# A two-way GRU with a mixture of experts beside it: the GRU's candidate state and the sum under its tanh move into a PSUM bank of their own

## The chip, the core and the metric

One core of a Trainium2 chip runs the whole program in one launch. The core has TensorE (matrix products, which read SBUF and write PSUM; PE in the profile, its weight loads PEld), VectorE (DVE), ScalarE (ACT), GpSimd (POOL) and SyncE (SP, which issues the DMAs here). PSUM has eight banks of 512 fp32 columns on 128 partitions. The metric is the device time of a run in microseconds, lower is better.

## The reference

Sixteen images of 224x224 go through a patch embedding and two Swin blocks (3136 tokens of 64 channels each), 32 text tokens are appended (3168 tokens), a two-way GRU with a gate and an output product is added, and then a mixture of eight experts of which two are taken per token:

```python
def step(h, xt):
    gh = h @ w_hh.T + b_hh
    r = jax.nn.sigmoid(xt[:, :H] + gh[:, :H])
    z = jax.nn.sigmoid(xt[:, H:2 * H] + gh[:, H:2 * H])
    n = jnp.tanh(xt[:, 2 * H:] + r * gh[:, 2 * H:])
    h_new = (1.0 - z) * n + z * h
    return (h_new, h_new)
...
for e in range(E):
    h = jax.nn.gelu(tokens @ w1[e] + b1[e], approximate=False)
    y = h @ w2[e] + b2[e]
    out = out + combine[:, e:e + 1] * y
```

H is 64. The GRU runs over the 3168 tokens of each image, forwards and backwards; each step needs the one before it.

## The kernel before

`swin` and `prepare` (lines 42 to 808) make the tokens and their normalised halves; the change does not touch them. `recur` (line 849) does the rest. It walks 3168 steps of the recurrence, both directions stacked on the 128 partitions (two times 64 channels) and 16 images as columns. Eight steps are a block (T8), two blocks an iteration of 16 steps, so there are 198 iterations. From iteration 100 on (FIRST) both directions have passed the middle and the experts' work on a tile of 256 columns (TW) can be done beside the recurrence: `mixture` issues its pieces after given steps of an iteration, by the table AT_GATE ... AT_OUT of lines 828 to 835, taken modulo 16. A tile is spread over some four iterations. The program order of every engine is thereby written out by hand: `recurrence(i, j)` and then `mixture(i, odd, j)` for each step j of 16, with a semaphore for each hand-over.

One step of the recurrence is this chain:

- ScalarE: tanh of both gates from the PSUM bank G, into `rz` (L1249), then `omz`, (1-z)/2 (L1251).
- VectorE: a scan makes the sum under the candidate's tanh, `pre_n`, from `rz` and G (L1380).
- VectorE: z*h rounded to fp16, `zh1` (L1386), in fp32, `zh` (L1387), and their difference `zh2` (L1389).
- ScalarE: the tanh of `pre_n` gives `n_` (L1253).
- VectorE: `n_` times `omz` as fp16, `zn1` (L1391), as fp32, `zn` (L1392), the difference `zn2` (L1394), and the new state `h` (L1397).
- TensorE (`state`, L1092): 18 products add the four fp16 pieces into G for the next step: six of `zh1`, three of `zh2`, six of `zn1`, three of `zn2`. The last lets ScalarE start the next step.

`n_` and `pre_n` lie in SBUF. Ahead of those 18 products TensorE is given, in each step, some of what the next block needs in the other G bank: one product of 512 columns that sets the biases (`set_biases`, L1084) before step 0 of a block, and nine input projections of 128 columns (L1087) spread over steps 1 to 7 by the table PROJ_AT.

For each tile and each pair of experts p, TensorE makes the up products (L1193 to L1199; six of 256 columns, contraction over 64 rows, into the banks U0 and U1) after steps 15, 3, 7 and 11 of an iteration, and behind them spreads the pair's two rows of routing weights over the partitions: two products of 256 columns from `sel16` and `cs` (48 rows each) into the bank W (L1202). ScalarE takes the gelu from U (L1312), VectorE multiplies it with the spread weights from W (L1484), and TensorE adds the down products into Y (L1225).

The eight banks are G0, G1, A, B, W, Y, U0 and U1: all are in use.

Of the kernel before, what the change touches and what calls it, by code (L numbers as in the profile page):

```python
# [11 lines left out]
F16 = mybir.dt.float16  # L12
# [804 lines left out]
NE = 8  # L817
# [31 lines left out]
def recur(nc, consts, hist, wih, whh, gvec, xparts, gru_w, out_w, router, wexp, b2w, sel_c, mvec, low_c, rank_c, resid, out):  # L849
# [5 lines left out]
    with ExitStack() as ctx:  # L855
# [26 lines left out]
        rz, pre_n = sb("rz", [128, 2, B, 2]), sb("pre_n", [128, B, 2])  # L882
        n_, omz, zh, zn = (sb(k, [128, B]) for k in ("n", "omz", "zh", "zn"))
# [10 lines left out]
        sel16 = mb("sel16", [48, NP, 2, 128], F16)  # L894
# [15 lines left out]
        cs = [mb(f"cs{u}", [48, TW], F16) for u in (0, 1)]  # L910
# [6 lines left out]
        A_, B_, W, Y = (bank("m_" + k) for k in "ABWY")  # L917
        U = [bank("m_U0"), bank("m_U1")]

# [147 lines left out]
        PROJ_AT = [range(0), range(0, 1), range(1, 2), range(2, 3), range(3, 4), range(4, 5), range(5, 7), range(7, 9)]  # L1067

        @block.tensor
        def _(pe):  # L1070
# [13 lines left out]
            def set_biases(u):  # L1084
                mm(G[u][:], bias_w[:], bias_at[:], start=True)
# [18 lines left out]
            set_biases(0)  # L1104
# [4 lines left out]
            def recurrence(i, jj):  # L1109
# [4 lines left out]
                if more and j == 0:  # L1114
                    set_biases(1 - u)
                if more and j == 1:
                    pe.wait_ge(x_loaded[1 - u], (i + 1 + u) * 64)
# [19 lines left out]
            def mixture(i, odd, j):  # L1137
# [48 lines left out]
                for p in range(NP):  # L1186
                    n = due(i, AT_UP[p], j)
                    if n is not None:
                        par = parity(AT_UP[p], odd)
                        if p == 0:  # L1190
                            pe.wait_ge(on["halved"], n + 1)
                            pe.wait_ge(on["comb_split"], n + 1)
                        if p or not (isinstance(n, int) and n == 0):  # L1193
                            pe.wait_ge(on["gelu_done"], n * NE + 2 * p)
                        for k, (w, v) in enumerate(((w_up1, xn1), (w_up2, xn1), (w_up1, xn2))):
                            for a in (0, 1):
                                last = mm(U[a][:, 0:TW], w[half[a], p].rearrange("p e c -> p (e c)"), v[par][half[a], :],
                                          start=k == 0, stop=k == 2)
                        last.then_inc(on["up_done"], 1)  # L1199
                        if p or not (isinstance(n, int) and n == 0):  # L1200
                            pe.wait_ge(on["weighted"], n * NE + 2 * p)
                        for a in (0, 1):  # L1202
                            last = mm(W[:, TW * a:TW * a + TW], sel16[:, p, a, :], cs[par][:])
                        last.then_inc(on["spread"], 1)
# [9 lines left out]
                if n is not None:  # L1214
# [3 lines left out]
                    mm(Y[:, 0:TW], bw1[:], cs[parity(AT_B2, odd)][:], stop=False)  # L1218
                    mm(Y[:, 0:TW], bw2[:], cs[parity(AT_B2, odd)][:], start=False, stop=False)
# [20 lines left out]
        def _(act):  # L1240
# [4 lines left out]
            def recurrence(i, jj):  # L1245
# [7 lines left out]
                A(n_[:], pre_n[:, :, 1], ACT.Tanh, scale=unscale).then_inc(n_ready, 1)  # L1253

            def mixture(i, odd, j):
# [44 lines left out]
                if n is not None:  # L1300
                    act.wait_ge(on["comb_t"], n + 1)
                    if not (isinstance(n, int) and n < 2):
                        act.wait_ge(on["spread"], (n - 1) * NP)
                    A(cs[parity(AT_CT, odd)][0:2 * NE], B_[0:2 * NE, 0:TW], ACT.Copy, scale=HSCALE).then_inc(on["comb_kept"], 1)
                for p in range(NP):
                    for a in (0, 1):
                        n = due(i, AT_UP[p] + WEIGH[a], j)
                        if n is not None:
                            act.wait_ge(on["up_done"], n * NP + p + 1)
# [16 lines left out]
        def _(dve):  # L1326
# [47 lines left out]
            def recurrence(i, jj):  # L1374
# [5 lines left out]
                V.tensor_tensor_scan(pre_n[:].rearrange("p b e -> p (b e)"), rz[:, 0].rearrange("p b e -> p (b e)"),  # L1380
# [10 lines left out]
                V.tensor_tensor(zn1[:], n_[:], omz[:], ALU.mult).then_inc(zn1_ready, 1)  # L1391
                V.tensor_tensor(zn[:], n_[:], omz[:], ALU.mult).then_inc(zn_ready, 1)  # L1392
# [38 lines left out]
            def mixture(i, odd, j):  # L1431
# [44 lines left out]
                for p in range(NP):  # L1476
                    for a in (0, 1):
                        n = due(i, AT_UP[p] + WEIGH[a], j)
                        if n is not None:
                            dve.wait_ge(on["spread"], n * NP + p + 1)  # L1480
# [3 lines left out]
                            V.tensor_tensor(hm[a][:], hg[a][:], W[:, TW * a:TW * a + TW], ALU.mult).then_inc(on["weighted"], 1)  # L1484
# [262 lines left out]
```

## Time and profile before

| what | value |
|---|---|
| median of 3 runs | 8719.31 us (8711.42 to 8726.1) |
| the profiled execution: its own time | 8705.27 us |
| its span | 8703.5 us |
| PE / PEld busy | 7363.5 us (85%) / 4696.4 us (54%) |
| DVE busy | 6226.3 us (72%) |
| ACT busy | 5207.4 us (60%) |
| POOL busy | 2730.0 us (31%) |
| mean granted TensorE clock | 0.742 of full speed |

The profile is one execution of the program, recorded by the chip. "Busy" is the time in which an engine had an instruction running. Matmuls are pipelined and the end of each is modelled by the profiler, so that a PE that reads as busy can still be waiting: starts are measured, ends are not. The span has three parts: swin and prepare up to about 3489.7 us, the recurrence alone up to about 5970 us ("first stretch" below), and the recurrence with the mixture beside it ("second stretch"), up to the end. The granted clock is 1 at 2.4 GHz and 0.5 at 1.2 GHz.

### The profile page before, as it was taken

To read this page: it belongs to the slowest core of one execution; us is meant where nothing else is said; L and a number is where in the kernel's file an instruction comes from. 1 tells how busy PE (TensorE), PEld (TensorE's weight loads), DVE (VectorE), ACT (ScalarE), POOL (GpSimd) and SP (SyncE) were. 2 spreads that over 40 slices of the span, in tenths; PEclk is the share of its full clock that TensorE was granted. 3 is DMA by queue.
4 is the path that set the end of the run, shared out by engine and by line. 5 is a ranking of instruction groups with operands and counts; after the bars stand their busy time and mean duration, and the time that the engine had idled before them with its cause. 6 is when DMAs were issued, how large, how long until landed. Compare 5 with 4: busy or idle time off the path is not lost.

```text
span 8703.5 us, 306365 instructions
## 1 busy us (share of the span) xinstructions
PE 7363.5 (85%) x109333; PEld 4696.4 (54%) x109333; DVE 6226.3 (72%) x30668; ACT 5207.4 (60%) x15592; POOL 2730.0 (31%) x3800
## 2 busy tenths in 40 slices
PE   7888888788888843777777777778999999999999
PEld 4555555455555511444444444445666666666665
DVE  6777777677777755666666666666777777777776
ACT  5777777677777754444444444444555555565555
POOL 4555555455555500000000000001444444444443
PEclk9999999999999965555555555555777777777776
DMA  0000000000000034000000000000111111111111
GB/s 22 12 12 12 12 13 12 16 18 20 20 18 20 19 114 129 14 11 10 11 11 10 11 10 11 11 11 21 29 29 29 29 29 29 29 29 29 29 29 24
DMA packets 610241, 208.48 MB, mean 24 GB/s; under 512 B 426976, under 2 KB 609424, under 8 KB 609696
## 3 DMA queue, kind: packets, MB, share of 16 engines
q1 hardware_dynamic: 609824, 202.09, 9.3%
q8 instruction: 363, 5.95, 0.3%
q14 instruction: 54, 0.44, 0.0%
HBM read 98.30 MB, written 103.55 MB: 23 GB/s over the span
## 4 chain that ended last, share of the span: by engine, by line
PE 46%; DVE 7%; ACT 4%; issue 2%; DMA 0%; POOL 0%; SPq 0%; DVEq 0%; ACTq 0%; POOLq 0%
PE g_G L1072 33%; DVE g_pre_n L1380 5%; PE m_Y L1139 5%; PE m_A L1139 4%; ACT g_rz L1249 4%; PE m_U L1139 3%; DVE g_zh L1386 2%; PE m_W L1139 1%; DVE m_hm L1484 0%; ACT m_hg L1312 0%; DVE g_zh L1389 0%; DVE g_zh L1387 0%; PE m_B L1139 0%; DMA g_ident<-consts 0%; DMA m_rv<-hist 0%
## 5 line engine op out<-in xcount | busy, mean ns | idle before, releaser
L1072 PE MATMUL g_G<-g_zh,g_wz 128*128 128x16 f16 (+1 forms) x28503 | 1626.3, 182 | 642.6 <-DVE g_zh L1386 605.7
L1072 PEld LDWEIGHTS g_G<-g_zh,g_wz 128*128 128x128 f16 x28503 | 1271.2, 107 | 1471.5 <-DVE g_zh L1386 1273.4
L1249 ACT ACTIVATE g_rz<-g_G 128x32 f32<-128x32 f32 x3168 | 631.5, 199 | 2318.9 <-PE g_G L1072 2318.9
L1072 PE MATMUL g_G<-g_zn,g_wh 128*128 128x16 f16 (+1 forms) x28503 | 1590.4, 180 | 0.1
L1380 DVE TENSOR_TENSOR_SCAN g_pre_n<-g_rz,g_G 128x32 f32<-128x32 f32 x3168 | 698.8, 221 | 1233.7 <-ACT g_rz L1249 1181.1
L1072 PEld LDWEIGHTS g_G<-g_zn,g_wh 128*128 128x128 f16 x28503 | 1175.9, 104 | 153.1 <-DVE g_zn L1391 0.2
L484 POOL TENSOR_TENSOR s<-s,mx 128x784 f32<-128x784 f32 x512 | 865.8, 1691 | 944.4 <-DVE mx L568 915.8
L1251 ACT ACTIVATE g_omz<-g_rz,g_half_s 128x16 f32<-128x16 f32 x3168 | 974.7, 308 | 103.3
L1554 POOL TENSOR_TENSOR m_dif<-m_fw,m_rv 128x256 f32<-128x256 f32 x99 | 71.5, 722 | 3047.1 <-DVE g_h L1397 3047.0
L1072 PE MATMUL g_G<-g_x,g_wi 128*128 128x128 f16 x3564 | 932.4, 315 | 0.0
L491 POOL TENSOR_TENSOR pn<-ex,rc 128x784 f32<-128x784 f32 x512 | 770.4, 1505 | 467.8 <-DVE rc L576 467.8
L574 DVE TENSOR_REDUCE sm<-ex 128x16 f32<-128x784 f32 x512 | 493.1, 963 | 408.1 <-ACT ex L404 408.1
L1253 ACT ACTIVATE g_n<-g_pre_n 128x16 f32<-128x16 f32 x3168 | 683.3, 216 | 7.6 <-DVE g_pre_n L1380 7.4
L260 PE MATMUL T<-ident,pn 128*128 128x128 f32 x4096 | 656.3, 283 | 17.1 <-ACT pt L412 4.7
L260 PEld LDWEIGHTS T<-ident,pn 128*128 128x128 f32 x4096 | 450.7, 141 | 395.0 <-issue 322.3
L1394 DVE TENSOR_TENSOR g_zn<-g_zn 128x16 f16<-128x16 f32 x3168 | 554.9, 175 | 108.0
L1389 DVE TENSOR_TENSOR g_zh<-g_zh 128x16 f16<-128x16 f32 x3168 | 554.4, 175 | 108.1
L412 ACT ACTIVATE pt<-T 128x392 f32<-128x392 f32 x1024 | 515.3, 503 | 177.7 <-PE T L260 174.5
L1391 DVE TENSOR_TENSOR g_zn<-g_n,g_omz 128x16 f16<-128x16 f32 x3168 | 556.2, 176 | 0.2 <-ACT g_n L1253 0.2
L1072 PEld LDWEIGHTS g_G<-g_x,g_wi 128*128 128x128 f16 x3564 | 352.7, 114 | 360.7 <-issue 338.4
L1387 DVE SCALAR_TENSOR_TENSOR g_zh<-g_rz,g_h 128x16 f32<-128x16 f32 x3168 | 538.5, 170 | 0.0
L1397 DVE SCALAR_TENSOR_TENSOR g_h<-g_zh,g_zn 128x16 f32<-128x16 f32 x3168 | 534.9, 169 | 0.0
(234 smaller groups left out, 13766.5 us busy)
## 6 DMA issues: line engine op xcount, KB each, us to landing
hist<-g_h SPq DMA_DIRECT2D x396, 64.0 KB, 2.0
m_res<-resid SPq DMA_DIRECT2D x198, 64.0 KB, 1.9
m_rv<-hist SPq DMA_DIRECT2D x396, 32.0 KB, 2.1
m_fw<-hist SPq DMA_DIRECT2D x396, 32.0 KB, 2.0
out<-m_y SPq DMA_DIRECT2D x198, 64.0 KB, 1.6
tok<-xo SPq DMA_DIRECT2D x64, 196.0 KB, 2.0
b_x<-tok SPq DMA_DIRECT2D x56, 224.0 KB, 3.1
resid<-b_res SPq DMA_DIRECT2D x56, 224.0 KB, 2.0
```

Source lines behind the costliest of these rows:

```text
L260: last = nc.tensor.transpose(T[:, j * 128:(j + 1) * 128], pn[(k - AV_LAG) % R][:, at:at + 2, :].rearrange("p h k -> p (h k)"), ident[:])
L484: TT(s2[k % R][:], s1[k % R][:], mx[k % R][:].unsqueeze(2).broadcast_to([128, HW, WT]), ALU.subtract).then_inc(shifted, 1)
L491: TT(pn[i][:, :, 0:WT], ex[i][:], rc[i][:].unsqueeze(2).broadcast_to([128, HW, WT]), ALU.mult).then_inc(probs, 1)
L1072: return nc.tensor.matmul(dst, a, b, start=start, stop=True, skip_group_check=True)
L1139: return nc.tensor.matmul(dst, a, b, start=start, stop=stop, skip_group_check=True)
L1249: A(rz[:, :, :, 1], RZ[u][:, :, j, :], ACT.Tanh, scale=0.5 * unscale).then_inc(rz_ready, 1)
L1251: A(omz[:], rz[:, 1, :, 1], ACT.Identity, scale=-0.5 * HSCALE, bias=half_s[:])
L1253: A(n_[:], pre_n[:, :, 1], ACT.Tanh, scale=unscale).then_inc(n_ready, 1)
L1380: V.tensor_tensor_scan(pre_n[:].rearrange("p b e -> p (b e)"), rz[:, 0].rearrange("p b e -> p (b e)"), NX[u][:, j].rearrange("p b e -> p ( ...
L1389: V.tensor_tensor(zh2[:], zh[:], zh1[:], ALU.subtract).then_inc(zh2_ready, 1)
L1391: V.tensor_tensor(zn1[:], n_[:], omz[:], ALU.mult).then_inc(zn1_ready, 1)
L1394: V.tensor_tensor(zn2[:], zn[:], zn1[:], ALU.subtract).then_inc(zn2_ready, 1)
```

## The change

Three edits, all in `recur`. `n_` and `pre_n` go from SBUF into a PSUM bank of their own, `g_N`. The bank that this takes is W's: the spreads are now written into the upper halves of U0 and U1. For that, the up products of a pair wait for the last use of the spreads before (`weighted`) as well as for the gelus, each spread has its own semaphore count, and ScalarE starts a gelu only when its half's spread is there, not when the up products are. `sel16` and `cs` are padded from 48 to 128 rows with zeros, so that the spreads use the whole array. And the bias product of 512 columns becomes two of 256, before steps 0 and 1 of a block; the projections start at step 2, two of them at step 4.

```diff
-        rz, pre_n = sb("rz", [128, 2, B, 2]), sb("pre_n", [128, B, 2])
-        n_, omz, zh, zn = (sb(k, [128, B]) for k in ("n", "omz", "zh", "zn"))
+        rz = sb("rz", [128, 2, B, 2])
+        omz, zh, zn = (sb(k, [128, B]) for k in ("omz", "zh", "zn"))
...
-        sel16 = mb("sel16", [48, NP, 2, 128], F16)
+        sel16 = mb("sel16", [128, NP, 2, 128], F16)
...
-        cs = [mb(f"cs{u}", [48, TW], F16) for u in (0, 1)]
+        cs = [mb(f"cs{u}", [128, TW], F16) for u in (0, 1)]
...
-        A_, B_, W, Y = (bank("m_" + k) for k in "ABWY")
+        N_ = bank("g_N")
+        n_, pre_n = N_[:, 0:B], N_[:, B:3 * B].rearrange("p (b e) -> p b e", e=2)
+        A_, B_, Y = (bank("m_" + k) for k in "ABY")
         U = [bank("m_U0"), bank("m_U1")]
+        W = [u[:, TW:2 * TW] for u in U]
...
-        PROJ_AT = [range(0), range(0, 1), range(1, 2), range(2, 3), range(3, 4), range(4, 5), range(5, 7), range(7, 9)]
+        PROJ_AT = [range(0), range(0), range(0, 1), range(1, 2), range(2, 4), range(4, 5), range(5, 7), range(7, 9)]
...
-            def set_biases(u):
-                mm(G[u][:], bias_w[:], bias_at[:], start=True)
+            def set_biases(u, q):
+                mm(G[u][:, 256 * q:256 * q + 256], bias_w[:], bias_at[:, 256 * q:256 * q + 256], start=q == 0)
...
-                if more and j == 0:
-                    set_biases(1 - u)
-                if more and j == 1:
+                if more and j < 2:
+                    set_biases(1 - u, j)
+                if more and j == 2:
                     pe.wait_ge(x_loaded[1 - u], (i + 1 + u) * 64)
...
                         if p or not (isinstance(n, int) and n == 0):
                             pe.wait_ge(on["gelu_done"], n * NE + 2 * p)
+                            pe.wait_ge(on["weighted"], n * NE + 2 * p)
...
-                        if p or not (isinstance(n, int) and n == 0):
-                            pe.wait_ge(on["weighted"], n * NE + 2 * p)
                         for a in (0, 1):
-                            last = mm(W[:, TW * a:TW * a + TW], sel16[:, p, a, :], cs[par][:])
-                        last.then_inc(on["spread"], 1)
+                            mm(W[a], sel16[:, p, a, :], cs[par][:]).then_inc(on["spread"], 1)
...
-                            act.wait_ge(on["up_done"], n * NP + p + 1)
+                            act.wait_ge(on["spread"], n * NE + 2 * p + a + 1)
...
-                V.tensor_tensor_scan(pre_n[:].rearrange("p b e -> p (b e)"), rz[:, 0].rearrange("p b e -> p (b e)"),
+                V.tensor_tensor_scan(N_[:, B:3 * B], rz[:, 0].rearrange("p b e -> p (b e)"),
...
-                V.tensor_tensor(zn1[:], n_[:], omz[:], ALU.mult).then_inc(zn1_ready, 1)
-                V.tensor_tensor(zn[:], n_[:], omz[:], ALU.mult).then_inc(zn_ready, 1)
+                V.tensor_tensor(zn1[:], n_, omz[:], ALU.mult).then_inc(zn1_ready, 1)
+                V.tensor_tensor(zn[:], n_, omz[:], ALU.mult).then_inc(zn_ready, 1)
...
-                            dve.wait_ge(on["spread"], n * NP + p + 1)
+                            dve.wait_ge(on["spread"], n * NE + 2 * p + a + 1)
...
-                            V.tensor_tensor(hm[a][:], hg[a][:], W[:, TW * a:TW * a + TW], ALU.mult).then_inc(on["weighted"], 1)
+                            V.tensor_tensor(hm[a][:], hg[a][:], W[a], ALU.mult).then_inc(on["weighted"], 1)
```

Each row of the program order below is a group of like instructions with the line that issues them, what they write and read, their size, and what the first of them waits for.

TensorE before, from the up products of a tile's first pair to the 18 state products of step 0 of the next iteration:

```order
L1139 MATMUL m_U<-m_xn_1,m_w_up 128x256 [waits m_gelu_done,m_comb_split,m_halved]
L1139 MATMUL m_U<-m_xn_1,m_w_up 128x256 x5
L1139 MATMUL m_W<-m_cs,m_sel 128x256 [waits m_weighted]
L1139 MATMUL m_W<-m_cs,m_sel 128x256
L958 UNCONDITIONAL_BRANCH
L958 BRANCH_PREFETCH_HINT
L1072 MATMUL g_G<-g_bias_at,g_bias_w 128x512
L1125 ISA
L1072 MATMUL g_G<-g_zh,g_wz 128x32 [waits g_zh1_ready]
```

The same place with the change:

```order
L1145 MATMUL m_U<-m_xn_1,m_w_up 128x256 [waits m_gelu_done,m_weighted,m_comb_split,m_halved]
L1145 MATMUL m_U<-m_xn_1,m_w_up 128x256 x5
L1145 MATMUL m_U<-m_cs,m_sel 128x256 x2
L961 UNCONDITIONAL_BRANCH
L961 BRANCH_PREFETCH_HINT
L1075 MATMUL g_G<-g_bias_at,g_bias_w 128x256
L1131 ISA
L1075 MATMUL g_G<-g_zh,g_wz 128x32 [waits g_zh1_ready]
```

The bias product ahead of the state products has half its columns, and the wait for `weighted` stands ahead of the up products in place of ahead of the spreads.

TensorE before, from the up products of the second pair (after step 3) to the state products of step 4:

```order
L1139 MATMUL m_U<-m_xn_1,m_w_up 128x256 [waits m_gelu_done]
L1139 MATMUL m_U<-m_xn_1,m_w_up 128x256 x5
L1139 MATMUL m_W<-m_cs,m_sel 128x256 [waits m_weighted]
L1139 MATMUL m_W<-m_cs,m_sel 128x256
L1072 MATMUL g_G<-g_x,g_wi 128x2x8x8
L1125 REGISTER_ALU
L1072 MATMUL g_G<-g_zh,g_wz 128x32 [waits g_zh1_ready]
```

The same place with the change:

```order
L1145 MATMUL m_U<-m_xn_1,m_w_up 128x256 [waits m_weighted,m_gelu_done]
L1145 MATMUL m_U<-m_xn_1,m_w_up 128x256 x5
L1145 MATMUL m_U<-m_cs,m_sel 128x256 x2
L1075 MATMUL g_G<-g_x,g_wi 128x2x8x8 x2
L1131 REGISTER_ALU
L1075 MATMUL g_G<-g_zh,g_wz 128x32 [waits g_zh1_ready]
```

Here the step has two projections ahead of its state products, where it had one. The order on VectorE and ScalarE is the same as before.

## Rows read from the trace of the kernel before

**Rows 1.** The page: shares of the chain that ended last, by engine.

```profile
PE 46%; DVE 7%; ACT 4%; issue 2%; DMA 0%; POOL 0%; SPq 0%; DVEq 0%; ACTq 0%; POOLq 0%
```

**Rows 2.** Groups by form, ScalarE, first stretch: count | busy us, mean ns | idle.

```profile
L1253 ACT ACTIVATE g_n<-g_pre_n 128x16 f32<-128x16 f32 x1584 | 341.2, 215 | 0.0
L1249 ACT ACTIVATE g_rz<-g_G 128x32 f32<-128x32 f32 x1584 | 315.2, 199 | 1351.9 <-PE g_G L1072 1351.9
```

**Rows 3.** Timeline of one step: ScalarE's, then VectorE's; start us, us.

```profile
4001.68 0.20 ACT L1249 ACTIVATE g_rz<-g_G 128x32 f32<-128x32 f32 x1 [0.85 <-PE g_G L1072]
...
4002.16 0.22 ACT L1253 ACTIVATE g_n<-g_pre_n 128x16 f32<-128x16 f32 x1
4003.23 0.20 ACT L1249 ACTIVATE g_rz<-g_G 128x32 f32<-128x32 f32 x1 [0.85 <-PE g_G L1072]
...
4001.91 0.22 DVE L1380 TENSOR_TENSOR_SCAN g_pre_n<-g_rz,g_G 128x32 f32<-128x32 f32 x1 [0.49 <-ACT g_rz L1249]
4002.05 0.15 DVE L1386 SCALAR_TENSOR_TENSOR g_zh<-g_rz,g_h 128x16 f16<-128x16 f32 x1
4002.12 0.17 DVE L1387 SCALAR_TENSOR_TENSOR g_zh<-g_rz,g_h 128x16 f32<-128x16 f32 x1
4002.32 0.18 DVE L1389 TENSOR_TENSOR g_zh<-g_zh 128x16 f16<-128x16 f32 x1
4002.41 0.18 DVE L1391 TENSOR_TENSOR g_zn<-g_n,g_omz 128x16 f16<-128x16 f32 x1
...
4002.71 0.18 DVE L1394 TENSOR_TENSOR g_zn<-g_zn 128x16 f16<-128x16 f32 x1
```

**Rows 4.** Timeline of TensorE's weight loads in that step, the last nine.

```profile
4002.64 0.24 PEld L1072 LDWEIGHTS g_G<-g_zn,g_wh 128*128 128x128 f16 x6
...
4002.94 0.16 PEld L1072 LDWEIGHTS g_G<-g_zn,g_wh 128*128 128x128 f16 x3
```

**Rows 5.** Timeline of a later step in which n is early: ScalarE, VectorE.

```profile
6034.45 0.22 ACT L1253 ACTIVATE g_n<-g_pre_n 128x16 f32<-128x16 f32 x1
...
6034.75 0.17 DVE L1389 TENSOR_TENSOR g_zh<-g_zh 128x16 f16<-128x16 f32 x1
6034.84 0.17 DVE L1391 TENSOR_TENSOR g_zn<-g_n,g_omz 128x16 f16<-128x16 f32 x1
...
6035.13 0.17 DVE L1394 TENSOR_TENSOR g_zn<-g_zn 128x16 f16<-128x16 f32 x1
```

**Rows 6.** Groups by form, second stretch, VectorE then ScalarE.

```profile
L1484 DVE TENSOR_TENSOR m_hm<-m_hg,m_W 128x256 f32<-128x256 f32 x728 | 304.0, 418 | 14.7
...
L1475 DVE SCALAR_TENSOR_TENSOR m_base<-m_xn,m_h 128x256 f32<-128x256 f32 x91 | 38.0, 418 | 0.0
...
L1298 ACT ACTIVATE m_wide_rs<-m_guess 128x256 f32<-128x256 f32 x91 | 36.2, 398 | 0.0
...
L1292 ACT ACTIVATE m_cen<-m_B 128x256 f32<-128x256 f32 x91 | 33.3, 366 | 0.0
```

**Rows 7.** Windows: stretches, two iterations, a part (us, busy, granted clock, DMA).

```profile
3489.70:5939.60 2449.90, 1849.29 (x30493) 1218.43 (x30493) 1570.37 (x12672) 1058.25 (x4752) 0.00 (x0) 0.50 0.06 11
6074.60:8558.50 2483.90, 2453.82 (x34582) 1718.82 (x34584) 1952.04 (x13104) 1488.35 (x6007) 1010.08 (x2549) 0.71 0.12 29
6811.40:6838.80 27.40, 27.15 (x382) 19.14 (x380) 21.33 (x144) 16.34 (x66) 11.09 (x28) 0.69 0.12 29
6838.80:6865.70 26.90, 26.65 (x382) 18.64 (x384) 21.42 (x144) 16.40 (x67) 10.57 (x29) 0.75 0.12 29
6825.10:6835.30 10.20, 9.95 (x165) 7.04 (x163) 8.49 (x55) 6.21 (x25) 3.35 (x6) 1.00 0.15 35
```

**Rows 8.** Timeline of the weight loads where a new iteration begins, cold.

```profile
6839.13 0.36 PEld L1139 LDWEIGHTS m_W<-m_cs,m_sel 48*128 48x128 f16 x2
6839.55 0.15 PEld L1072 LDWEIGHTS g_G<-g_bias_at,g_bias_w 64*128 64x128 f16 x1
6840.32 0.32 PEld L1072 LDWEIGHTS g_G<-g_zh,g_wz 128*128 128x128 f16 x9 [0.62 <-issue]
```

More of the change, by code:

```diff
@@ L1103, in _ @@
             pe.wait_ge(x_loaded[0], 64)
-            set_biases(0)
+            for q in (0, 1):
+                set_biases(0, q)
             for i in range(len(PROJ)):
@@ L1217, in mixture @@
                         pe.wait_ge(on["done"], n)
-                    mm(Y[:, 0:TW], bw1[:], cs[parity(AT_B2, odd)][:], stop=False)
-                    mm(Y[:, 0:TW], bw2[:], cs[parity(AT_B2, odd)][:], start=False, stop=False)
+                    mm(Y[:, 0:TW], bw1[:], cs[parity(AT_B2, odd)][0:48], stop=False)
+                    mm(Y[:, 0:TW], bw2[:], cs[parity(AT_B2, odd)][0:48], start=False, stop=False)
                 for p in range(NP):
@@ L1252, in recurrence @@
                 act.wait_ge(pre_n_ready, s + 1)
-                A(n_[:], pre_n[:, :, 1], ACT.Tanh, scale=unscale).then_inc(n_ready, 1)
+                A(n_, pre_n[:, :, 1], ACT.Tanh, scale=unscale).then_inc(n_ready, 1)
             def mixture(i, odd, j):
@@ L1302, in mixture @@
                     if not (isinstance(n, int) and n < 2):
-                        act.wait_ge(on["spread"], (n - 1) * NP)
+                        act.wait_ge(on["spread"], (n - 1) * NE)
                     A(cs[parity(AT_CT, odd)][0:2 * NE], B_[0:2 * NE, 0:TW], ACT.Copy, scale=HSCALE).then_inc(on["comb_kept"], 1)
```

## The prediction, made before the changed kernel ran

> **What bounds the kernel now.** I read the chain of waits first, then the stretches, then single steps in the timeline. The chain puts 46% of the span on TensorE and little on the others [rows 1]. That would make the 18 state products the thing to shorten. But the ends of matmuls are modelled, so I went to the starts. The recurrence alone is the plain case: 1584 steps in 2449.9 us [rows 2, 7], so 1.547 us each, at the 1.2 GHz level throughout.
>
> One such step [rows 3]: the gates' tanh starts at 4001.68, the scan at 4001.91, n's tanh at 4002.16 and ends at 4002.38, zn1 starts at 4002.41, zn behind it, zn2 at 4002.71 and ends at 4002.89, and the next gates' tanh starts at 4003.23. TensorE loads the six weights for zn1 from 4002.64 (after those of zh) and the three for zn2 only from 4002.94 [rows 4], 0.05 us after zn2's end. The first six are over by 4002.88, so TensorE waits at least 0.06 us before zn2's products. The step is bounded by latency: gates' tanh, scan, n's tanh, zn1, zn, zn2, three products. TensorE's columns don't count here, nor does a 512-column bias product, which at 1.2 GHz takes 0.43 us and fits in: zn2's loads are over at 4003.10, and the next zh1, which like this one ends 0.52 us after its gates' tanh (4002.05 + 0.15), at 4003.75.
>
> So n's tanh and its operands are on the path of every such step, and the change touches exactly them. But there is a second way to zn1. VectorE takes its instructions in order, and ahead of zn1 stands zh2, which started at 4002.32, 0.03 us after zh's end (4002.12 + 0.17). zn1 followed it after 0.09 us [rows 3]. In a later step, n's tanh was over at 6034.67, long before zn1 could start; and zn1 again started 0.09 us after zh2 [rows 5]. So zn1 starts now about when the order of VectorE lets it start in any case. That caps the gain.
>
> **Part 1: n and its sum in PSUM.** Three terms.
>
> ScalarE, reading. Copy-like activations of 256 elements take 366 ns from PSUM and 398 ns from SBUF [rows 6]: 32 ns less. The gates' tanh (32 elements, from PSUM) takes 199 ns and n's (16 elements, from SBUF) 215 [rows 2], which agrees. I take 32 ns off n's tanh. Its writing to PSUM is in no row; the nearest is the reading, so between 32 ns less and 32 ns more; I take 0.
>
> VectorE, reading n from PSUM. A product with one operand in PSUM takes 418 ns for 256 elements, the same as one with all its operands in SBUF, 418 [rows 6]. I take 0, with 32 ns per instruction (ScalarE's difference, the other way round) as the upper end. The scan's writing to PSUM shows nowhere either: 0, with ends of -32 and +32.
>
> What of this reaches the step? n would be ready 32 ns sooner, but zn1 waits for its turn behind zh2. Two things change. zn1 starts when its turn comes and not when n arrives, and zn, behind an instruction that did not wait, follows a little closer. From zh2's start to zn2's start is 0.39 us where n is waited for [rows 3] and 0.38 us where it is early [rows 5]; two more steps of each kind in the trace read the same. The hundredths leave 0 to 20 ns; the unrounded stamps of these same instructions give 392 and 380, so I take 12 ns. Behind zn2 nothing changes: its products follow by 0.05 us, and TensorE, with its 0.06 us to spare, doesn't become the bound. As long as the scan's writing takes no more than some 25 ns above what the tanh's writing saves, the 12 ns hold; they don't get larger if ScalarE saves more.
>
> Sum for the first stretch: 1584 x 0.012 = 19.0 us.
>
> The Trainium skill speaks against this part. "Perfetto Trace Analysis", section "Optimizing Scalar/DVE Operations", gives a data access overhead of about 60 ns for VectorE on SBUF and 125 on PSUM, and for ScalarE 93 on SBUF and 51 on PSUM. For ScalarE the 32 ns above agree in sign; for VectorE our equal 418 ns do not. By the page zn1 and zn would each cost up to 65 ns more, which is the rival "VectorE pays" below with a larger price. "ScalarE: Activation LUTs", section "Step-by-step: what each stage is for", says that writing to PSUM is the quicker way too; no run here shows it, and by the cap it would add nothing.
>
> **Part 2: bias in two, projections moved.** In the first stretch nothing comes of it: steps with the 512-column product, with one projection and with two are all inside the mean of 1.547 us and none waits for TensorE. In the second stretch the mean iteration is 2483.9 us / 91 = 27.30 us, 1.706 us a step, at a mean granted clock of 0.71 [rows 7]. Some steps there are bound by TensorE. At the iteration's start, with the clock at 0.5, the spreads' loads start at 6839.13, the bias product's at 6839.55, and the state products' only at 6840.32, with 0.62 us ahead of them in which no load ran and nothing was waited for [rows 8]: TensorE was still streaming.
>
> Halving the bias product there saves 256 columns, 0.213 us at 1.2 GHz. Against it: behind the 64-row bias product the 128-row load came about 0.12 us late (0.77 us from load to load, less a spread's second half of 0.22 us and 512 columns, 0.43 us) [rows 8]. The padded spreads are 128 rows between 64-row up products and a 64-row bias, so I charge two more such changes, 0.10 each (0 to 0.12). Net for step 0: -0.01 us. Before step 4, after the second pair's up products, stands one projection more: +0.107 us at 1.2 GHz. Steps 8 and 12 run at 2.4 GHz and have the room. The other half of the bias, before step 1, follows only the two small products of b2: hidden. The gelu waits for its spread, some 0.2 us later in cold steps; it ends about 1 us ahead of the next gates' tanh there, and is hidden. Part 1 gives 12 ns in the six or seven steps that are still bound by latency, -0.08 us. Sum per iteration: -0.01 + 0.107 - 0.08 = +0.02 us, or +2 us over the stretch; ends of -0.2 and +0.3 us (-20 and +30 us).
>
> And I expect the stretch to give even less. An iteration with a short part at 2.4 GHz (mean 0.69) takes 27.4 us, one with a long part (0.75) 26.9 us [rows 7]. In the first of them it is at 2.4 GHz for the 10.2 us from 6825.1, and the mean of 27.30 lies between the two kinds. If an iteration ends sooner, the next rise may fall later in its program, and more of it runs at 1.2 GHz; then small savings and costs are taken back by the clock. I put 0 for this stretch.
>
> **Part 3: more rows in the spreads.** The time of a product goes by its columns in the rows I have; 48 or 128 rows cost the same. It could matter to the clock, see below.
>
> Sum: -19 us, and 0.4 us for the few half-filled iterations at the start of the second stretch. The profiled execution had 8705.3 us (span 8703.5), 14 us under the median; 8705.3 - 19.4 = 8685.9, and by the median 8719.3 - 19.4 = 8699.9, or 8700 us.
>
> **The rivals.**
>
> *No gain.* The scan's writing to PSUM costs 32 ns, and n arrives when it did: 8719 us. For it: no row shows the write. Against it: ScalarE's 32 ns are themselves measured.
>
> *VectorE pays for PSUM: slower.* zn1 and zn read n from PSUM, both on the path. If each costs ScalarE's difference of 32 ns, a step is 64 - 12 = 52 ns longer, 82 us in the first stretch and 8 steps x 96 x 0.052 = 40 us in the second: 8841 us. The point from which it turns the sign is 6 ns per instruction. Against it: the equal 418 ns [rows 6].
>
> *The whole saving arrives.* If something lets zn1 pass or zh2 comes sooner, 32 ns x 1584 = 51 us, and up to twice that with the write's 32 ns: 8668 to 8618 us. Against it stands VectorE's order [rows 3, 5].
>
> *The clock.* The padded spreads keep more of the array busy, and in the iterations of a longer fast part (0.75) the time is 0.5 us less [rows 7]. If the fast part is long in every iteration, 96 x 0.5 = 48 us, with the 19: 8652 us. For it: two kinds of iteration follow each other with the same program, so little decides between them. Against it: the give and take above.
>
> **How the numbers follow.** Forecast 0.50 (its own range 8690 to 8708), no gain 0.17, VectorE pays 0.15, whole saving 0.07, clock 0.11. A measurement of this kernel tells some 0.2%, 17 us, from no change; the forecast is just beyond it. Faster by more than that: 0.32 of the forecast's 0.50, and both of 0.07 and 0.11: 0.50. Within: 0.18 of the forecast, 0.15 of no gain: 0.33. Slower: 0.15 and 0.02 of no gain: 0.17. The range leaves out the whole saving, most of the clock's gain beyond 50 us and the upper two thirds of "VectorE pays": 8655 to 8735 us.
>
> **What would show it.** In the profile after, the first stretch takes 2431 us for 1584 steps (1.535 us each). n's tanh reads about 184 ns (215 now); if it reads 150, ScalarE's write saves too, with the same step. zn1 starts 0.09 us after zh2 and the n tanh ends over 0.04 us ahead of it; zh2 to zn2 is 0.38 us. zn1 and zn stay at 175 and 168 ns. The second stretch keeps 27.3 us per iteration. The prediction is wrong if zn1 or zn get longer or start further apart, if a step takes below 1.53 us, or if the granted clock of the second stretch leaves 0.69 to 0.73.

## The result and the profile after

The changed kernel took 8626.72 us (median of 4 runs, 8624.62 to 8630.89), the kernel before 8720.01 in the same runs (8711.42 to 8726.1): ratio 0.9896, 95% interval 0.9883 to 0.9908. The prediction was 8700 with a range of 8655 to 8735: faster, as forecast, but by 93 us and not by 19.

The profiled executions (spans 8703.5 and 8623.3 us) differ by 80.2 us. Both stretches first, the recurrence alone and then 95 iterations of the stretch with the experts' work (iterations 100 to 194, the same for every kernel below). The columns are the window, its length, busy us of PE, PEld, DVE, ACT and POOL, granted clock (a share of 2.4 GHz), share and GB/s of DMA. Before (its first stretch is in [rows 7]):

```profile
5969.52:8558.49 2588.97, 2546.49 (x35938) 1786.64 (x35939) 2025.97 (x13644) 1542.20 (x6238) 1042.59 (x2624) 0.71 0.12 29
```

After:

```profile
3492.53:5921.46 2428.93, 1835.48 (x30691) 1216.37 (x30690) 1549.94 (x12672) 1000.03 (x4753) 0.00 (x0) 0.50 0.06 11
5951.11:8473.71 2522.60, 2480.93 (x36126) 1673.69 (x36126) 2051.53 (x13644) 1532.00 (x6238) 1052.32 (x2624) 0.81 0.13 30
```

The first stretch lost 21.0 us; its clock is 0.50 as before. The 95 iterations lost 66.4 us (27.25 us each before and 26.55 after), and there the granted clock went from 0.71 to 0.81. The rest, start and end, is 7.2 us longer. The chain of waits shows none of this; its shares by engine are those of [rows 1], POOLq and ACTq swapped:

```profile
PE 46%; DVE 7%; ACT 4%; issue 2%; DMA 0%; POOL 0%; SPq 0%; DVEq 0%; POOLq 0%; ACTq 0%
```

**The first stretch.** Groups by form, count | busy us, mean ns | idle, for [rows 2]; ScalarE, then VectorE:

```profile
L1253 ACT ACTIVATE g_rz<-g_G 128x32 f32<-128x32 f32 x1585 | 317.0, 200 | 1390.2 <-PE g_G L1075 1390.2
L1257 ACT ACTIVATE g_N<-g_N 128x16 f32<-128x16 f32 x1584 | 266.1, 168 | 0.0
...
L1384 DVE TENSOR_TENSOR_SCAN g_N<-g_rz,g_G 128x32 f32<-128x32 f32 x1584 | 362.7, 229 | 772.9 <-ACT g_rz L1253 772.9
L1395 DVE TENSOR_TENSOR g_zn<-g_N,g_omz 128x16 f16<-128x16 f32 x1584 | 265.7, 168 | 0.0
L1396 DVE TENSOR_TENSOR g_zn<-g_N,g_omz 128x16 f32<-128x16 f32 x1584 | 260.9, 165 | 0.0
```

and VectorE's in the kernel before:

```profile
L1380 DVE TENSOR_TENSOR_SCAN g_pre_n<-g_rz,g_G 128x32 f32<-128x32 f32 x1584 | 349.4, 221 | 773.4 <-ACT g_rz L1249 773.4
L1391 DVE TENSOR_TENSOR g_zn<-g_n,g_omz 128x16 f16<-128x16 f32 x1584 | 277.7, 175 | 0.0
...
L1392 DVE TENSOR_TENSOR g_zn<-g_n,g_omz 128x16 f32<-128x16 f32 x1584 | 267.0, 169 | 0.0
```

n's tanh fell from 215 to 168 ns, the scan rose from 221 to 229, zn1 and zn fell from 175 and 169 to 168 and 165. One step in the timeline (start us, us), which answers to [rows 3]:

```profile
4259.32 0.20 ACT L1253 ACTIVATE g_rz<-g_G 128x32 f32<-128x32 f32 x1 [0.87 <-PE g_G L1075]
...
4259.82 0.17 ACT L1257 ACTIVATE g_N<-g_N 128x16 f32<-128x16 f32 x1
...
4259.97 0.18 DVE L1393 TENSOR_TENSOR g_zh<-g_zh 128x16 f16<-128x16 f32 x1
4260.06 0.17 DVE L1395 TENSOR_TENSOR g_zn<-g_N,g_omz 128x16 f16<-128x16 f32 x1
...
4260.34 0.18 DVE L1398 TENSOR_TENSOR g_zn<-g_zn 128x16 f16<-128x16 f32 x1
...
4260.86 0.20 ACT L1253 ACTIVATE g_rz<-g_G 128x32 f32<-128x32 f32 x1 [0.87 <-PE g_G L1075]
```

n is there at 4259.99 and zn1 starts at 4260.06, 0.09 us behind zh2: it waits for its turn now, and 0.07 us lie idle between n and its first reader. Over the 1584 steps zn1 starts 733 ns after the gates' tanh in both kernels; zn follows it after 84 ns in place of 93, and zn2 starts 12 ns sooner (1016 against 1028).

**The second stretch.** One iteration of before and the part of it at 2.4 GHz; then three iterations of after in a row, and the part at 2.4 GHz in the second of them:

```profile
7084.40:7111.88 27.48, 27.23 (x382) 19.15 (x382) 21.33 (x144) 16.37 (x66) 11.15 (x29) 0.69 0.12 29
7098.20:7108.50 10.30, 10.05 (x166) 7.13 (x164) 8.44 (x55) 6.32 (x26) 3.43 (x6) 1.00 0.16 37
```

```profile
7065.95:7092.13 26.18, 25.67 (x384) 17.86 (x386) 21.64 (x145) 16.36 (x67) 11.24 (x29) 0.84 0.13 30
7092.13:7118.62 26.49, 26.29 (x382) 17.37 (x380) 21.58 (x144) 16.23 (x66) 11.07 (x29) 0.82 0.13 30
7118.62:7145.30 26.68, 26.43 (x382) 17.77 (x383) 21.96 (x145) 16.29 (x67) 11.26 (x29) 0.82 0.13 30
...
7100.93:7118.03 17.10, 16.94 (x261) 11.26 (x257) 15.08 (x97) 11.19 (x45) 6.00 (x11) 1.00 0.11 25
```

Before, the clock rose 13.8 us after the iteration began, late in step 7. After, it rises 8.8 us in, late in step 4. Over the 95 iterations it rose in step 7 in 89 of them before; after, in steps 4, 5 and 6 in 20, 36 and 36. Counting a step as run at 2.4 GHz when its mean granted clock is over 0.75, step 6 is so in 82% of the iterations (none before), step 7 in 98% (2% before) and step 15 in 56% (20% before). From one start of the gates' tanh to the next, step 6 went from 1.84 to 1.59 us, step 7 from 1.99 to 1.67 and step 15 from 1.94 to 1.66: 0.84 us of an iteration. Other steps gave some of it back: step 0 +0.06, step 4 +0.10, step 8 +0.11, step 12 +0.07.

### The profile page after: what moved, and what is told of

It is laid out like the page before. It is cut to its first block, busy times and chain, and to the rows that moved or that the text cites. A ratio compares the mean times of both kernels' runs of the same rounds, so it can differ in the third digit from the quotient of the medians.

```text
span 8623.3 us, 307873 instructions
## 1 busy us (share of the span) xinstructions
PE 7287.9 (85%) x109729; PEld 4576.7 (53%) x109729; DVE 6231.3 (72%) x30668; ACT 5139.2 (60%) x15592; POOL 2741.9 (32%) x3800
## 4 chain that ended last, share of the span: by engine, by line
PE 46%; DVE 7%; ACT 4%; issue 2%; DMA 0%; POOL 0%; SPq 0%; DVEq 0%; POOLq 0%; ACTq 0%
PE g_G L1075 33%; DVE g_N L1384 5%; PE m_U L1145 5%; ACT g_rz L1253 4%; PE m_Y L1145 4%; PE m_A L1145 4%; DVE g_zh L1390 2%; PE m_B L1182 0%; PE m_B L1214 0%; DVE m_hm L1488 0%; DVE g_zh L1393 0%; DVE g_zh L1391 0%; ACT m_hg L1316 0%; PE m_B L1145 0%; DMA g_ident<-consts 0%
## 5 line engine op out<-in xcount | busy, mean ns | idle before, releaser
L1075 PE MATMUL g_G<-g_zh,g_wz 128*128 128x16 f16 (+1 forms) x28503 | 1607.9, 180 | 630.7 <-DVE g_zh L1390 613.2
L1075 PEld LDWEIGHTS g_G<-g_zh,g_wz 128*128 128x128 f16 x28503 | 1220.5, 104 | 1456.6 <-DVE g_zh L1390 1269.8
L1384 DVE TENSOR_TENSOR_SCAN g_N<-g_rz,g_G 128x32 f32<-128x32 f32 x3168 | 724.8, 229 | 1069.0 <-ACT g_rz L1253 985.2
L1075 PE MATMUL g_G<-g_x,g_wi 128*128 128x128 f16 x3564 | 817.3, 301 | 0.0
L1390 DVE SCALAR_TENSOR_TENSOR g_zh<-g_rz,g_h 128x16 f16<-128x16 f32 x3168 | 565.1, 178 | 3.1
L1257 ACT ACTIVATE g_N<-g_N 128x16 f32<-128x16 f32 x3168 | 532.2, 168 | 7.2 <-DVE g_N L1384 7.1
L1395 DVE TENSOR_TENSOR g_zn<-g_N,g_omz 128x16 f16<-128x16 f32 x3168 | 530.6, 167 | 0.0
```

What stands on the lines that cost most here:

```text
L1075: return nc.tensor.matmul(dst, a, b, start=start, stop=True, skip_group_check=True)
L1384: V.tensor_tensor_scan(N_[:, B:3 * B], rz[:, 0].rearrange("p b e -> p (b e)"), NX[u][:, j].rearrange("p b e -> p (b e)"), 0.0, ALU.mult, A ...
L1390: V.scalar_tensor_tensor(halves(zh1[:]), z, 1.0, before, ALU.add, ALU.mult).then_inc(zh1_ready, 1)
```

## The experiments

Three causes stood to choose from for the 0.70 us an iteration that the forecast did not have: the 128-row spreads ("Rows"), the halved bias with the moved projections ("Moves"), and the shorter steps through n in PSUM ("Short steps"). Each kernel ran three rounds beside the kernel before; "iteration" and "clock" are of the 95 iterations in its profiled run, "step" is of the first stretch. A letter alone, as (c), is short for the label that begins with it.

| kernel | median us | ratio to before, 95% | step, us | iteration, us | clock |
|---|---|---|---|---|---|
| before | 8709 to 8720 | | 1.547 | 27.25 | 0.71 |
| changed kernel | 8626.7 | 0.9896 (0.9883-0.9908) | 1.533 | 26.55 | 0.81 |
| a_whole_bias | 8637.9 | 0.9912 (0.9895-0.9928) | 1.533 | 26.65 | 0.81 |
| b_n_in_sbuf | 8679.5 | 0.9963 (0.9948-0.9977) | 1.547 | 26.85 | 0.79 |
| c_rows | 8703.7 | 0.9989 (0.9980-0.9999) | 1.550 | 27.13 | 0.76 |
| d_split | 8714.9 | 1.0004 (0.9995-1.0014) | 1.547 | 27.25 | 0.71 |
| i_rows_split | 8665.0 | 0.9943 (0.9926-0.9960) | 1.547 | 26.75 | 0.80 |
| l_72_rows | 8690.4 | 0.9976 (0.9966-0.9985) | 1.533 | 27.24 | 0.72 |
| g_full_rows | 8608.0 | 0.9878 (0.9861-0.9894) | 1.533 | 26.41 | 0.81 |
| e_order | 8439.3 | 0.9686 (0.9670-0.9702) | 1.500 | 25.21 | 0.85 |
| f_order_before | 8706.5 | 0.9999 (0.9990-1.0009) | 1.547 | 27.21 | 0.68 |
| k_order_rows_split | 8548.4 | 0.9819 (0.9803-0.9835) | 1.547 | 25.61 | 0.85 |
| j_order_72 | 8478.7 | 0.9734 (0.9718-0.9750) | 1.500 | 25.62 | 0.79 |
| h_both | 8457.5 | 0.9718 (0.9702-0.9734) | 1.500 | 25.11 | 0.85 |

**a_whole_bias.** The changed kernel, bias whole again:

```diff
-PROJ_AT = [range(0), range(0), range(0, 1), range(1, 2), range(2, 4), ...
+PROJ_AT = [range(0), range(0, 1), range(1, 2), range(2, 3), range(3, 4), ...
...
-mm(G[u][:, 256 * q:256 * q + 256], bias_w[:], bias_at[:, 256 * q:256 * q + 256], start=q == 0)
+mm(G[u][:], bias_w[:], bias_at[:], start=True)
```

> The changed kernel, with the bias in one 512-column product again and the projections in their old places. Three theories for the 70 us that the second stretch gained against the forecast (27.30 to 26.58 us an iteration). Rows: the 128-row spreads raise the granted clock; then this kernel keeps the gain, second stretch within 0.2 us an iteration of the changed kernel's 26.58, total 8607 to 8647 us. Moves: halving the bias and moving the projections brought it; then the second stretch goes back to about 27.2 us an iteration, total about 8690. Short steps: n in PSUM brought it; total as under Rows. The first stretch stays at 1.533 us a step under all three.

8637.9 us: 11 more than the changed kernel, with intervals that overlap, and the same clock. The gain does not need the moves where n is in PSUM. (With n in SBUF they matter: see i_rows_split.)

**b_n_in_sbuf.** The changed kernel with one line undone:

```diff
-N_ = bank("g_N")
+N_ = sb("N", [128, 512])
```

> The changed kernel, with n and its sum back in SBUF. Rows: the first stretch goes back to 1.547 us a step (+21 us), the second keeps its early rise of the clock and loses at most 0.1 us an iteration (+0 to +10 us); total 8648 to 8660 us. Moves: the same. Short steps: both gains go; total about 8718.

8679.5, between the theories. The first stretch is back at 1.547 us a step, the 21 us that all three had. The second keeps a clock of 0.79, but an iteration is 0.30 us longer, 28 us over the 95: n in PSUM is worth more there than the 0.1 us that "Rows" allowed, and less than all of it.

**c_rows.** The kernel before with the padding alone (the products of b2, which read `cs` too, keep their 48 rows):

```diff
-sel16 = mb("sel16", [48, NP, 2, 128], F16)
+sel16 = mb("sel16", [128, NP, 2, 128], F16)
...
-cs = [mb(f"cs{u}", [48, TW], F16) for u in (0, 1)]
+cs = [mb(f"cs{u}", [128, TW], F16) for u in (0, 1)]
```

> The kernel before, with the spreads' operands padded from 48 to 128 rows and nothing else. Rows: first stretch unchanged at 1.547 us a step; in the second the granted clock rises from 0.71 to about 0.8, 26.5 to 26.9 us an iteration, total 8650 to 8680 us. Moves or Short steps: no difference, 8719 (or some 10 to 15 us slower, for two more changes of row count around each pair's spreads at 0.10 us each).

The clock rose to 0.76, in steps 6 and 7 above all (step 6 from 1.84 to 1.56 us). Yet the total is only 0.1% better: step 0 became 0.28 us longer (2.16 to 2.39 us where it ran at 1.2 GHz) and step 8 0.10 us. "Rows" is right on the clock and wrong on the sum. (Its first stretch reads 1.550 us a step, 5 us more in all, in this one profile; i_rows_split with the same rows has 1.547. This is left open.)

In step 8 the trace shows two things. TensorE's loads for the state products start 0.21 us later (0.97 against 0.76 us after the gates' tanh, medians), behind two more changes of tile size. But zn2 comes late too, by 0.06 us, and the step's last loads by 0.08. On VectorE, zh1 took 150 ns before and takes 223 here; in the changed kernel, with the same 128-row spreads, it takes 283. GpSimd and VectorE around step 8, before and in the changed kernel (start us, us):

```profile
7098.33 0.72 POOL L1607 TENSOR_TENSOR m_gate<-m_gate,m_dif 128x256 f32<-128x256 f32 x1
...
7099.25 0.15 DVE L1386 SCALAR_TENSOR_TENSOR g_zh<-g_rz,g_h 128x16 f16<-128x16 f32 x1
```

```profile
7105.92 0.72 POOL L1611 TENSOR_TENSOR m_gate<-m_gate,m_dif 128x256 f32<-128x256 f32 x1
...
7106.39 0.28 DVE L1390 SCALAR_TENSOR_TENSOR g_zh<-g_rz,g_h 128x16 f16<-128x16 f32 x1
```

Before, GpSimd's product ended 0.20 us before zh1 began. With step 7 shorter it still runs when zh1 begins, and zh1 ends 0.03 us after it: so in the changed kernel here, and in the medians of c, b and e_order too. That GpSimd's product makes zh1 longer is read from these rows; no run moves it alone.

**d_split.** The kernel before with the inverse of a's diff alone.

> The kernel before, with the bias in two products and the projections moved, nothing else. Rows or Short steps: within 20 us of 8719. Moves: second stretch at a granted clock near 0.8 and some 0.6 us less an iteration, total about 8660 us. The first stretch stays at 1.547 us a step in any case.

No difference and no change of the clock. Step 0 lost 0.21 us where it ran at 1.2 GHz (2.16 to 1.96), step 4 grew by 0.10. Over all 95 iterations step 0 lost 0.15 us, and steps 4, 7 and 15 grew by 0.10, 0.03 and 0.01, so that the iteration stayed at 27.25 us.

**i_rows_split.** The kernel before with the diffs of c and d together.

> The kernel before with the 128-row spreads, the bias in two and the projections moved; n, its sum and the spreads' bank as before. It separates the edits' sum (c_rows 8704, d_split 8715, before 8712) from b_n_in_sbuf's 8680, which has the spreads in the up products' banks too. If the edits help each other because what the split takes from step 0 lets the clock's rise come in time, this one has b_n_in_sbuf's second stretch (26.85 us an iteration, clock 0.79) and 8680 us. If they add, 27.13 us an iteration and 8706. If the gain of b_n_in_sbuf is from the spreads' new bank and the two semaphores, likewise 8706.

8665 us. The two edits alone are worth -8 and +3 us, together -48: they don't add. So the moves, worth about 11 us where n is in PSUM (a), are worth some 39 on top of the rows where it is in SBUF. The gain needs neither the new bank of the spreads nor the semaphores; with them (b) it is 8679.5, 0.1 us an iteration more, at intervals that overlap. What b pays there was not followed further.

**l_72_rows.** The changed kernel, the operands of the spreads 72 rows high (added rows are zero in every case):

```diff
-sel16 = mb("sel16", [128, NP, 2, 128], F16)
+sel16 = mb("sel16", [72, NP, 2, 128], F16)
...
-cs = [mb(f"cs{u}", [128, TW], F16) for u in (0, 1)]
+cs = [mb(f"cs{u}", [72, TW], F16) for u in (0, 1)]
```

> The changed kernel with the spreads' operands of 72 rows in place of 128: more than half of the rows, so the same change of tile size around them, but 24 zero rows more than before in place of 80. If it is the rows that stream that raise the clock: the granted clock of the second stretch falls from 0.81 towards 0.71 to 0.75 and the iteration goes from 26.55 to 27.0 to 27.3 us, total 8665 to 8700. If it is anything else in the change (order, banks, shorter steps): 0.81, 26.55 us and 8627 as the changed kernel. First stretch 1.533 us a step.

```profile
5952.36:8540.01 2587.65, 2562.55 (x36128) 1738.41 (x36129) 2038.19 (x13644) 1529.86 (x6237) 1047.99 (x2624) 0.72 0.12 29
```

The granted clock falls from 0.81 to 0.72 and the iteration goes to 27.24 us. Instructions, order and banks are those of the changed kernel. So 56 rows of zeros in eight products an iteration are worth 0.68 us an iteration, 64 us in all: on this kernel it is the rows of the spreads that raise the clock.

The same kernel prices the change of tile size. TensorE's loads (start, us) where an iteration begins at 1.2 GHz, in d_split (48 rows) and in l_72_rows:

```profile
7063.22 0.34 PEld L1142 LDWEIGHTS m_U<-m_xn,m_w_up 64*128 64x128 f16 x6
7063.62 0.36 PEld L1142 LDWEIGHTS m_W<-m_cs,m_sel 48*128 48x128 f16 x2
7064.05 0.15 PEld L1072 LDWEIGHTS g_G<-g_bias_at,g_bias_w 64*128 64x128 f16 x1
7064.61 0.32 PEld L1072 LDWEIGHTS g_G<-g_zh,g_wz 128*128 128x128 f16 x9 [0.41 <-issue]
```

```profile
7065.09 0.35 PEld L1145 LDWEIGHTS m_U<-m_xn,m_w_up 64*128 64x128 f16 x6
7065.84 0.13 PEld L1145 LDWEIGHTS m_U<-m_cs,m_sel 72*128 72x128 f16 x2 [0.41 <-issue]
7066.38 0.10 PEld L1075 LDWEIGHTS g_G<-g_bias_at,g_bias_w 64*128 64x128 f16 x1 [0.41 <-issue]
7066.70 0.19 PEld L1075 LDWEIGHTS g_G<-g_zh,g_wz 128*128 128x128 f16 x4 [0.22 <-issue]
```

From the up products' load to the state products' it is 1.39 us with 48 rows and 1.61 with 72: 0.22 us for two changes between a 64-row and a 128-row tile. The Trainium skill names a cause, without a price: "TensorEngine Tiling (Array Packing)", section "Key Properties", says that changing the tiling mode drains TensorE. These rows agree, at 0.11 us a change.

**g_full_rows.** The changed kernel, with the bias and b2 products on 128 rows too:

```diff
-bias_w, bias_at = sb("bias_w", [64, 128], F16), sb("bias_at", [64, 512], F16)
+bias_w, bias_at = sb("bias_w", [128, 128], F16), sb("bias_at", [128, 512], F16)
...
-bw1, bw2 = mb("bw1", [48, 128], F16), mb("bw2", [48, 128], F16)
+bw1, bw2 = mb("bw1", [128, 128], F16), mb("bw2", [128, 128], F16)
```

> The changed kernel with the bias products' and the two products of b2 on 128 rows as well (the added rows are zero). Rows theory: no loss, and the load behind the bias no longer comes 0.1 us late, so step 0 of the second stretch gets 0.1 to 0.2 us shorter and the clock is at least 0.81; 26.3 to 26.5 us an iteration, total 8605 to 8625. If the padding did nothing to the clock and only the change of tile size counts: the same 0.1 to 0.2 us without a change of the clock, 8610 to 8620. If the rival holds that more rows cost in themselves: above 8627. First stretch unchanged at 1.533 us a step.

8608 us, 26.41 us an iteration; step 0 went from 2.11 to 1.93 us and the clock stayed: the late load went, as both held. No sign that more rows cost in themselves.

Two things more are in this profile. The clock stayed (0.81) although nearly as many zero elements were added as between 72 and 128 rows in the spreads: 64 rows on 1024 columns of bias and 80 on 512 of b2, 106,000 an iteration, against 56 rows on 2048 columns, 115,000. So zero rows raised the clock in the spreads and not here, on a base that already had 0.81; why was not tested. And step 8 stayed too, 1.63 us against 1.65, although here it has two changes of tile size less and its state products' loads start 0.71 us after the gates' tanh, ahead of the 0.76 of before: zh1 takes 282 ns, as in the changed kernel. So the tile size is not what step 8 pays.

The intervals of this kernel and the changed one overlap a little, so the total by itself would not prove a gain.

**e_order.** The changed kernel with another order on TensorE and VectorE:

```diff
-pe.wait_ge(zh2_ready, s + 1)
-state(zh2, wz1, None, *to)
 pe.wait_ge(zn1_ready, s + 1)
 state(zn1, wh1, wh2, *to)
+pe.wait_ge(zh2_ready, s + 1)
+state(zh2, wz1, None, *to)
...
-dve.wait_ge(zh_ready, s + 1)
-V.tensor_tensor(zh2[:], zh[:], zh1[:], ALU.subtract).then_inc(zh2_ready, 1)
...
+dve.wait_ge(zh_ready, s + 1)
+V.tensor_tensor(zh2[:], zh[:], zh1[:], ALU.subtract).then_inc(zh2_ready, 1)
```

On VectorE zh2 now stands behind zn1 and zn, ahead of zn2.

> The changed kernel with VectorE doing zh2 behind zn, not ahead of zn1, and TensorE taking zn1's six products ahead of zh2's three. In the changed kernel n's tanh ends at 664 ns after the gates' tanh starts and zn1 starts only at 733, 0.09 us behind zh2. If the order of VectorE is what caps the gain, zn1 starts when n arrives, about 35 ns sooner; the first stretch goes from 1.533 to about 1.50 us a step (-49 us) and total to about 8560 to 8585. If what bounds the step then is zn2, now behind zh2 on VectorE too, or TensorE, the step gains under 10 ns and the total stays within 15 us of 8627.

8439.3 us, 187 below the changed kernel. Its step:

```profile
4240.10 0.17 ACT L1257 ACTIVATE g_N<-g_N 128x16 f32<-128x16 f32 x1
...
4240.30 0.17 DVE L1393 TENSOR_TENSOR g_zn<-g_N,g_omz 128x16 f16<-128x16 f32 x1
4240.39 0.17 DVE L1394 TENSOR_TENSOR g_zn<-g_N,g_omz 128x16 f32<-128x16 f32 x1
4240.47 0.17 DVE L1396 TENSOR_TENSOR g_zh<-g_zh 128x16 f16<-128x16 f32 x1
4240.59 0.17 DVE L1398 TENSOR_TENSOR g_zn<-g_zn 128x16 f16<-128x16 f32 x1
```

zn1 starts 0.03 us after n, and the first stretch takes 1.500 us a step, 52.9 us less: the cap was the order (TensorE's was changed with VectorE's, so that it would not wait for zh2 first). The second lost 1.35 us an iteration, 128 us over the 95, which no theory had: the clock went on to 0.85, step 0 lost 0.26 us, and steps 2, 7, 8, 9, 12 and 13 lost 0.10 to 0.18 us each.

**f_order_before.** The same reorder on the kernel before.

> The kernel before with the same reorder as e_order (zh2 behind zn on VectorE, zn1's products ahead of zh2's on TensorE). There n's tanh ended only 0.03 us ahead of zn1's start, so zn1 waited for n and not for its turn. If e_order gained because the order was the cap that n's earlier arrival ran into, the reorder alone gives almost nothing here: 1.54 to 1.55 us a step in the first stretch, total within 25 us of 8712. If the reorder shortens a step by itself, whatever n does, it takes 0.03 us off here too: 1.513 us a step, total about 8620 or below.

No difference, 1.547 us a step: where n comes late the order costs nothing.

```profile
5975.58:8560.79 2585.21, 2518.57 (x35938) 1789.17 (x35939) 1938.77 (x13644) 1546.15 (x6237) 1047.56 (x2624) 0.68 0.12 29
```

In the second stretch steps 2, 9, 12 and 13 got 0.06 to 0.08 us shorter (step 12: 1.596 to 1.534), and the granted clock fell from 0.71 to 0.68; steps 0 and 15, now cold in nearly every iteration, took back 0.20 us. The rise of the clock came in step 8 in 90 of the iterations, where it had come in step 7. This is the give-and-take of the forecast, and here it holds.

**k_order_rows_split.** i_rows_split with the same reorder.

> i_rows_split with the same reorder, n in SBUF. Same question where the clock already rises early: if the reorder needs n to come early, within 25 us of i_rows_split's 8665 and 1.547 us a step; if not, about 8570 and 1.513.

```profile
5973.42:8405.91 2432.49, 2358.68 (x36128) 1626.87 (x36129) 1978.68 (x13644) 1528.45 (x6238) 1046.70 (x2624) 0.85 0.13 31
```

8548.4 against i's 8665.0: both theories wrong. The first stretch gained nothing, as the one said; the second lost 1.15 us an iteration, the clock going from 0.80 to 0.85 and step 15 at 2.4 GHz in 97% of the iterations. The edit that is worth nothing on the kernel before is worth 117 us here.

**j_order_72.** e_order with l's diff.

> e_order with spreads of 72 rows in place of 128. First stretch 1.500 us a step. The two ways to the clock are told apart in the second stretch: if the rows are needed whatever the length of a step, the granted clock falls from 0.85 towards 0.72 and the iteration from 25.2 us towards 26.8, total about 8560 to 8600. If the shorter steps by themselves leave little enough idle time, the clock keeps 0.82 or more and the total is within 30 us of 8439.

8478.7 us, between the two: the clock fell to 0.79, not to 0.72, and the rows are worth 39 us here. Both ways exist: denser steps raise the clock without the rows (0.79 against l's 0.72), and rows raise it further.

**h_both.** e_order with g's diff.

> e_order with the bias products' and b2's products on 128 rows too: the two changes that gained over the changed kernel (8608 and 8439 against 8627), together. If both hold, step 0 loses another 0.1 to 0.2 us: 8415 to 8430 us, first stretch 1.500 us a step. If the clock is already up at step 0 in most iterations and the 0.1 us of a late load is all there was, 8425 to 8440.

8457.5 us, above both forecasts, its runs from 8429.3 to 8473.7 with mean clocks of 0.785 to 0.770 over the span: the same program does not always get the same clock. Whether the padding of the bias adds to e_order is not settled; e_order, 8433.3 to 8441.6, is the fastest kernel found with a steady time.

## Why the prediction missed

**The step that failed** is the last of part 2: "then small savings and costs are taken back by the clock. I put 0 for this stretch." In its place the 95 iterations got shorter by 0.70 us each, at a granted clock of 0.81. The prediction's own sign of being wrong, a granted clock outside 0.69 to 0.73, came. What the text held to be a rule of this stretch is one of two things that the clock does. The same reorder is taken back on the kernel before, where the clock rises in step 7 (f: clock 0.71 to 0.68, 0 us), and multiplied on a kernel where it mostly rises in step 5 or 6 (k: 0.80 to 0.85, -117 us). That the place of the rise decides fits both, but no run moves it alone. Part 3 put the rows of the spreads at nothing in time, and the forecast at nothing in clock; on the changed kernel they are worth 64 us (l).

**The rival named the clock** is what happened, by its own mechanism, the padded rows: with 72 rows the clock is 0.72 again (l). Its chance of 0.11 was too small, and its size, 96 x 0.5 us, was bounded by the better of the two kinds of iteration seen before (26.9 us at 0.75 [rows 7]); after, the mean is 26.55 at 0.81, a kind that the trace of before did not have. The sum with the first stretch gave 8652; measured 8626.7. But the rows alone are worth 8 us (c): they pay 0.22 us at step 0 for changes of tile size, and 0.10 at step 8, where zh1 takes longer beside GpSimd. With the halved bias, which takes 0.21 us from step 0, it is 48 us (i), and n in PSUM adds 28 us in the 95 iterations over b. Why rows and split together give more than their sum is read only from the step means: in c step 15 ran at 2.4 GHz in 15% of the iterations and step 1 in 7%, in i in 44 and 45%. What makes the clock rise sooner there was not isolated.

**What held.**

- The cap by VectorE's order: 2431 us forecast for the first stretch, 2428.9 measured; zn1 0.09 us behind zh2; zh2 to zn2 0.37 us, forecast 0.38. e_order and f_order_before confirm the cap from both sides: -33 ns where n is early, 0 where it is late.
- n's tanh: 184 ns forecast, 168 measured. If reading PSUM saves ScalarE the 32 ns of [rows 6], writing it saves the other 15; no run separates the two. The scan, which writes there, is 8 ns longer. Neither moves the start of zn1, 733 ns after the gates' tanh in both kernels: the gain is behind it, as forecast (12 ns a step forecast, 13 measured).
- VectorE's instructions do not get longer by reading n from PSUM: zn1 and zn 168 and 165 ns against 175 and 169. The rival at 8841 us falls. The Trainium skill, "Perfetto Trace Analysis", section "Optimizing Scalar/DVE Operations", has 60 ns of overhead on SBUF and 125 on PSUM for VectorE; these rows differ from it, and the measurement decides.
- The price of the halved bias, -0.213 us forecast, -0.205 in d; one projection more ahead of step 4, +0.107 forecast, +0.10 in d; a change of tile size, 0.10 us, here 0.11.
- The take-back, on the kernel before: the two terms of the split came to no gain (d: 1.0004, 0.9995 to 1.0014), and neither did the reorder (f).

**What else was off.** "Steps 8 and 12 run at 2.4 GHz and have the room": both got longer. Step 8 went from 1.54 to 1.65 us; g_full_rows shows that the tile size is not the reason, and the rows show zh1 at 283 ns beside GpSimd's product in place of 150. Step 12 went from 1.60 to 1.67. It is 1.67 in the changed kernel, a, g and l, which have n and its sum in PSUM, and 1.60 in b, c, d and i, which have them in SBUF: zh1 starts 0.49 us after the gates' tanh in the changed kernel and 0.37 in b (medians). So here n and its sum in PSUM do cost the step 0.07 us, 7 us over the 95 iterations, by a later start of zh1, whose reason is open; with the other order it is 1.49 (e_order). The two stamps behind the 12 ns of part 1 read 393 and 379 ns, 14 apart and not 12; the sum stands within that. And step 0: the net of -0.01 us at 1.2 GHz was +0.02 where rows and split stand alone (i: 2.16 to 2.19 us) and +0.10 in the changed kernel (2.26).

## What to carry to other kernels

Where TensorE's granted clock moves between its two levels inside a loop, an edit is not worth its microseconds alone: look at whether the rise comes earlier or later, from the clock by step, and combine edits before judging them, since here one of +3 and one of -8 us made -48 together and one of 0 made -117 on another base. Zero rows that fill a product's tile are a cheap thing to try on that clock: in the spreads they were worth 64 us, in the bias and b2 products they did not move it. Put products of one tile height side by side, since each change of height cost 0.11 us at the iteration's start. When an operand comes earlier and the gain is capped by a queue's order, reorder the queue: this was worth twice the change itself, 187 us, of which 53 are in the first stretch. And when one step gets shorter, look at what the other engines now run beside the next one.

## What the runs showed of the hardware

- Rows of zeros can move the clock: 72 against 128 rows in eight products of 256 columns an iteration, nothing else changed, 0.72 against 0.81 granted. Filling the bias and b2 products to 128 rows as well left it at 0.81.
- TensorE's busy share, as the profile models it, does not tell these kernels apart: PE is busy 98% of the 95 iterations both before (0.71) and after (0.81), 99% in l_72_rows (0.72) and 97% in k_order_rows_split (0.85).
- Two changes between a 64-row and a 128-row tile: the state products' loads start 0.22 us later at 1.2 GHz (l_72_rows against d_split) and 0.21 at 2.4 GHz (step 8, c_rows against before).
- VectorE's zh1 (16 elements, all operands in SBUF): 150 ns in step 8 of before, with GpSimd idle, and 283 in the changed kernel, with a product of 256 elements running on GpSimd.
- ScalarE on 16 elements: 215 ns with both operands in SBUF, 168 with both in PSUM.
